# A join of triangular inverses in 64x64 quarters with SBUF copies, and a changed order of projection, tanh, silu and transfers

## The edit

- The join works on 64x64 quarters. For batch entries 0 and 1 the operands stay where they are, for 2 and 3 SyncE copies them to the other half of the partitions (`LJ`, `XJ`), and their products go to the other half of the bank. Each half of the join has four products over 64 rows, where it had four over 128 rows.
- `YJ` is copied as 128x128 instead of 64x256, the last copy (`join`) as two of 64x128.
- SyncE issues these three transfers around the gather, ahead of the feed-forward weights.
- TensorE: five parts of projection 2 (c > 0), or all of it and the first part of the output product (c = 0), stand ahead of `y_join`.
- ScalarE: the second tanh stands ahead of `join`. VectorE: the first silu stands ahead of the recursion, and for c > 0 the first tap of convolution 2 ahead of the additions to x.
- Products, waits and signals that do nothing in the first or last chunk of a head are left out, and counts are adapted (`chained`, `carried`).

```diff
+def chained(n):
+
+    return n - n // CH
+
...
+            def turned_join(n, q):
+
+                past(sp, "x21_done", n)
+                past(sp, "LT_ready", B * n + B)
+                sp.dma_start(LJ[HB:P, :, :], LT[q][0:HB, 2:B, HB:P]).then_inc(s["halves_in"], 16)
+
+            def halves(n):
+
+                past(sp, "X_ready", 7 * n + 5)
+                sp.dma_start(XJ[HB:P, :, :], X[0:HB, 0, 2:B, :]).then_inc(s["halves_in"], 16)
+                past(sp, "X_ready", 7 * n + 6)
+                sp.dma_start(XJ[0:HB, :, :], XT[HB:P, 2:B, HB:P]).then_inc(s["XTJ_in"], 16)
...
+                if st.recur:
+                    turned_join(st.n, st.p)
                 if st.turn:
                     gather(st)
+                if st.recur:
+                    halves(st.n)
+                if st.turn:
                     for i in done_jobs(st, 0):
                         next_weights(i + 1)
...
             def y_join(st):
                 hold(pe, s["X_ready"], 7 * st.n + 7)
-                for i in range(B):
-                    last = nc.tensor.matmul(lev[HB:P, 2 * P + i * HB:2 * P + (i + 1) * HB], LT[st.p][:, i, HB:P], X[:, 0, i, :], start=True, stop=True)
+                past(pe, "halves_in", 32 * st.n + 32)
+                for i in range(2):
+                    at = slice(2 * P + i * HB, 2 * P + (i + 1) * HB)
+                    nc.tensor.matmul(lev[HB:P, at], LT[st.p][0:HB, i, HB:P], X[0:HB, 0, i, :], start=True, stop=True)
+                    last = nc.tensor.matmul(lev[0:HB, at], LJ[HB:P, i, :], XJ[HB:P, i, :], start=True, stop=True)
                 last.then_inc(s["yps_done"], 1)
 
             def x_join(st):
                 hold(pe, s["Y_ready"], 2 * st.n + 2)
-                for i in range(B):
-                    last = nc.tensor.matmul(lev[0:HB, 2 * P + i * HB:2 * P + (i + 1) * HB], YJ[:, i, :], XT[:, i, HB:P], start=True, stop=True)
+                past(pe, "XTJ_in", 16 * st.n + 16)
+                for i in range(2):
+                    at = slice(3 * P + i * HB, 3 * P + (i + 1) * HB)
+                    nc.tensor.matmul(lev[0:HB, at], YJ[HB:P, i, :], XT[HB:P, i, HB:P], start=True, stop=True)
+                    last = nc.tensor.matmul(lev[HB:P, at], YJ[0:HB, i, :], XJ[0:HB, i, :], start=True, stop=True)
                 last.then_inc(s["x21_done"], 1)
...
                     turn(1)
                     x_32(st)
                     proj(1, 5, 6)
-                    proj(2, 0, 6)
+                    for part in range(4):
+                        proj(2, part, 6)
+                    turn(2)
+                    proj(2, 4, 6)
+                    proj(2, 5, 6)
+                    if len(units(n)) == 1:
+                        output(st, 0, 1)
                 else:
...
                     proj(1, 5, 6)
+                    for part in range(5):
+                        proj(2, part, 6)
...
                 y_join(st)
                 if c:
-                    proj(2, 0, 6)
-                past(pe, "W_ready", B * n + 2)
-                pair_of(st, "qs_done", 0, 4, lambda i: qry[0:DK, i, :], lambda i: S[:, i, :], product=c > 0)
-                turn(2)
-                if c == 0:
-                    for part in (1, 2, 3):
-                        proj(2, part, 6)
+                    proj(2, 5, 6)
+                if c:
+                    past(pe, "W_ready", B * carried(n) + 2)
+                    pair_of(st, "qs_done", 0, 4, lambda i: qry[0:DK, i, :], lambda i: S[:, i, :])
+                if c:
+                    turn(2)
+                elif len(units(n)) == 1:
+                    past(pe, "E_ready", n + 2)
+                    output(st, 1, 2)
+                    turn(3)
                 x_join(st)
+                past(pe, "PT_ready", n + 1)
                 if c:
-                    proj(2, 1, 6)
-                past(pe, "PT_ready", n + 1)
-                pair_of(st, "qs_done", 1, 7, lambda i: qry[0:DK, i, :], lambda i: S[:, i, :], product=c > 0)
-                turn(3)
+                    pair_of(st, "qs_done", 1, 7, lambda i: qry[0:DK, i, :], lambda i: S[:, i, :])
+                if c or len(units(n)) != 1:
+                    turn(3)
...
                 def join():
                     past(a, "x21_done", n + 1)
-                    nc.scalar.activation(XT[0:HB, :, HB:P], lev[0:HB, 2 * P:].rearrange("p (b t) -> p b t", b=B), ACT.Copy).then_inc(s["XT_ready"], 1)
+                    for h in range(2):
+                        last = nc.scalar.activation(XT[0:HB, 2 * h:2 * h + 2, HB:P], lev[h * HB:(h + 1) * HB, 3 * P:].rearrange("p (b t) -> p b t", b=2), ACT.Copy)
+                    last.then_inc(s["XT_ready"], 1)
...
-                                 (R_, copy_yj), (R_, lambda: read_qs(0)), (T_, lambda: tokens(st, 2)), (R_, join), (R_, lambda: read_qs(1)),
+                                 (R_, copy_yj), (R_, lambda: read_qs(0)), (T_, lambda: tokens(st, 2)), (P_, lambda: tanh(st, 1)), (R_, join), (R_, lambda: read_qs(1)),
                                  (T_, lambda: tokens(st, 3)), (n == NS - 1, lambda: copies(1)), (n == NS, lambda: exponential(1)),
-                                 (P_, lambda: tanh(st, 1)), (P_, lambda: tap0(st, 2)), (True, lambda: heads(1)), (T_, lambda: jobs(1)), (T_, norms), (True, lambda: heads(2)), (R_, lambda: gate_tanh(0)),
+                                 (P_, lambda: tap0(st, 2)), (True, lambda: heads(1)), (T_, lambda: jobs(1)), (T_, norms), (True, lambda: heads(2)), (R_, lambda: gate_tanh(0)),
...
-                                 (R_, lambda: w_pair(0)), (R_, lambda: w_pair(1)), (n == 0, set_mask), (True, lambda: lows(0)), (O_, gated), rec(0), rec(1),
-                                 rec(2), rec(3), (P_, lambda: silu(st, 0)), rec(4), (O_, low), (P_, lambda: conv(st, 1, 1)), (P_, lambda: conv(st, 1, 2)),
+                                 (R_, lambda: w_pair(0)), (R_, lambda: w_pair(1)), (n == 0, set_mask), (True, lambda: lows(0)), (O_, gated), (P_, lambda: silu(st, 0)), rec(0), rec(1),
+                                 rec(2), rec(3), rec(4), (O_, low), (P_, lambda: conv(st, 1, 1)), (P_, lambda: conv(st, 1, 2)),
                                  (P_, lambda: conv(st, 1, 3)), rec(5), rec(6), (True, lambda: lows(1)), (P_, lambda: silu(st, 1)), rec(7),
-                                 (one, lambda: add_x(0)), rec(8), (one, lambda: add_x(1)), rec(9), (P_, lambda: conv(st, 2, 1)), rec(10),
+                                 (P_ and c > 0, lambda: conv(st, 2, 1)), (T_ and c > 0, lambda: recursion(8)), (one, lambda: add_x(0)),
+                                 (T_ and c == 0, lambda: recursion(8)), (T_ and c > 0, lambda: recursion(9)), (one, lambda: add_x(1)),
+                                 (T_ and c == 0, lambda: recursion(9)), (P_ and c == 0, lambda: conv(st, 2, 1)), rec(10),
```

More of the change, by code:

```diff
@@ L92 @@
     L_moved rec_done Xb_ready X_stored XT_stored X_loaded XT_loaded block_in
+    halves_in XTJ_in
     ks_done qs_done W_ready qs_read yps_done Y16_ready Y_ready xps_done X_ready x21_done XT_ready
@@ L115, in delta_tiles @@
         "Y32": sb("Y32", [P, B, HB // 2]),
-        "YJ": sb("YJ", [P, B, HB]),
+        "YJ": sb("YJ", [P, 2, HB]),
         "X": sb("X", [P, 2, B, HB]),
@@ L625, in stage_delta_rule @@
         onT = [sb(f"onT{q}", [P, 2 * 6, P], F16) for q in range(2)]
+        LJ = sb("LJ", [P, 2, HB])
+        XJ = sb("XJ", [P, 2, HB])
         ones = sb("ones", [P, P])
@@ L877, in step @@
                 if st.recur:
-                    past(pool, "su_done", 2 * n)
+                    past(pool, "su_done", 2 * chained(n))
                     if n == 0:
                         pool.wait_ge(s["set_done"], 1)
-                    for i in range(B):
+                    for i in range(B if c < CH - 1 else 0):
                         nc.gpsimd.tensor_scalar(K2[:, i, :], tok[st.p][:, i, K_AT:K_AT + DK], Em[st.p][:, i, P - 1:P], None,
@@ L1023, in gates @@
                         pe.wait_ge(s["wg_ready"], st.k + 1)
-                    past(pe, "qs_read", B * n + 2 * pair + 2)
+                    past(pe, *(("qs_read", B * carried(n) + 2 * pair + 2) if st.c else ("gate_ready", 2 * n - 1)))
                     if pair and len(units(n)) == 2:
@@ L1034, in gates, with pair_of @@
                     last.then_inc(s["gate_done"], 1)
[L1036 to L1040, removed]
+            def pair_of(st, done, pair, at, lhsT, rhs, rows=P):
                 for i in range(2):
@@ L1044, in pair_of, with output @@
                 last.then_inc(s[done], 1)
-            def output(st):
+            def output(st, lo=0, hi=4):
                 n = st.n
                 for e, u in enumerate(units(n)):
+                    if not lo <= 2 * e + 1 or not 2 * e < hi:
+                        continue
                     past(pe, f"onT_in{u % 2}", 16 * (u // 2 + 1))
@@ L1053, in output @@
                     for i in range(2):
+                        if not lo <= 2 * e + i < hi:
+                            continue
```

(84 more changed lines are left out.)

## The program it belongs to

```python
def step(S, inp):
    q_t, k_t, v_t, g_t, b_t = inp
    S = S * jnp.exp(g_t)[..., None, None]
    kv = jnp.einsum('bhk,bhkv->bhv', k_t, S)
    delta = (v_t - kv) * b_t[..., None]
    S = S + jnp.einsum('bhk,bhv->bhkv', k_t, delta)
    o = jnp.einsum('bhk,bhkv->bhv', q_t, S)
    return (S, o)
_, o = jax.lax.scan(step, S0, xs)                  # B, T, H, DK, DV = 4, 512, 16, 96, 192
o = o * rsqrt(mean(o * o) + EPS) * norm_weight * silu(hidden @ Wg)
return o.reshape(B, T, VAL_DIM) @ Wo               # q, k, v come from a 4-tap causal convolution and silu
```

## Baseline

| | before |
|---|---|
| time, median of 3 | 2225.74 us (2225.25 to 2231.46) |
| profiled execution: time, span | 2227.09 us, 2225.3 us |
| TensorE (PE) busy | 2124.3 us, 95% |
| VectorE (DVE) busy | 1909.2 us, 86% |
| ScalarE (ACT) busy | 1372.9 us, 62% |
| GpSimd (POOL) busy | 1042.6 us, 47% |
| granted TensorE clock, mean | 0.98 |

### Profiler output for the unedited kernel

One profiled execution on the slowest core, in us unless ns is written; L12 is line 12 of the kernel. 1 busy time (PEld: TensorE's weight loads), 2 busy tenths in 40 slices (PEclk: granted clock), 3 DMA queues, 4 the chain that ended last, 5 costly groups with the idle time before them and its releaser, 6 DMA issues. The chain is left out here.

```text
span 2225.3 us, 58497 instructions
## 1 busy us (share of the span) xinstructions
PE 2124.3 (95%) x21537; PEld 1485.9 (67%) x21560; DVE 1909.2 (86%) x4323; ACT 1372.9 (62%) x3891; POOL 1042.6 (47%) x1539
## 2 busy tenths in 40 slices
PE   5899999999999999999999999999999998868998
PEld 3576777777777777777777777777777765744544
DVE  8999988888889898989898989898999885467786
ACT  5566666666666667676776767766656554214665
POOL 2546454544445454545354545454535352125554
PEclk9999999999999999999999999999999999888999
DMA  5122333333333234433343443332232222140000
GB/s 140 51 70 75 85 84 82 85 85 86 85 81 85 71 84 95 95 87 95 90 95 92 94 94 95 94 76 67 61 68 52 58 52 55 28 168 6 22 22 29
DMA packets 455177, 169.17 MB, mean 76 GB/s; under 512 B 378310, under 2 KB 433894, under 8 KB 454380
## 3 DMA queue, kind: packets, MB, share of 16 engines
q1 hardware_dynamic: 454892, 165.43, 30.7%
HBM read 83.30 MB, written 56.90 MB: 63 GB/s over the span
## 5 line engine op out<-in xcount | busy, mean ns | idle before, releaser
L1494 DVE SCALAR_TENSOR_TENSOR d_y<-bank,d_cw,d_y 128x508 f32<-128x508 f32 (+2 forms) x576 | 421.8, 732 | 9.5 <-ACT d_y L1256 1.3
L853 POOL TENSOR_SCALAR d_ms<-d_sso 128x4 f32<-128x4 f32 x64 | 14.6, 228 | 524.9 <-ACT d_junk L1395 524.9
L800 POOL TENSOR_TENSOR d_Gm<-cst,gh 128x512 f16<-128x512 f32 x128 | 131.1, 1045 | 189.3 <-DVE d_ohl L1661 189.3
L1667 DVE SCALAR_TENSOR_TENSOR x<-bank,x 128x512 f32<-128x512 f32 x128 | 88.1, 689 | 139.6 <-PE bank L1067 139.6
L836 POOL TENSOR_TENSOR d_V<-d_tok,d_kinv 128x640 f32<-128x640 f32 (+1 forms) x128 | 109.7, 878 | 176.6 <-DVE d_prod L1583 170.1
L1263 ACT ACTIVATE d_th<-d_y 128x512 f32<-128x512 f32 x192 | 121.4, 632 | 113.6 <-DVE d_y L1500 88.9
L1256 ACT ACTIVATE d_y<-bank,d_cw 128x512 f32<-128x512 f32 x192 | 131.0, 683 | 66.1 <-PE bank L919 63.7
L883 POOL TENSOR_SCALAR d_K<-d_tok,d_Em 128x96 f32<-128x96 f32 x256 | 156.0, 624 | 0.1
L1305 ACT ACTIVATE d_tok<-bank 128x384 f32<-128x384 f32 x256 | 125.7, 491 | 39.4 <-PE bank L935 35.6
L1385 ACT ACTIVATE d_Dl<-bank 128x384 f32<-128x384 f32 x128 | 62.3, 491 | 123.5 <-PE bank L1043 123.5
L1380 ACT ACTIVATE d_thg<-bank 128x384 f32<-128x384 f32 x128 | 62.2, 486 | 119.7 <-PE bank L1031 119.7
(11 more groups left out here) (337 smaller groups left out, 6542.1 us busy)
## 6 DMA issues: line engine op xcount, KB each, us to landing
normed<-d_ohl SPq DMA_DIRECT2D x64, 384.0 KB, 3.7
lt_blocks<-d_LT SPq DMA_DIRECT2D x64, 256.0 KB, 2.9
d_fw<-turned_gate_w SPq DMA_DIRECT2D x32, 256.0 KB, 3.1
d_X<-x_blocks SPq DMA_DIRECT2D x128, 64.0 KB, 2.4
d_XT<-x_blocks SPq DMA_DIRECT2D x128, 64.0 KB, 2.4
d_fw<-turned_val_w SPq DMA_DIRECT2D x32, 256.0 KB, 3.2
d_fw<-turned_out_w SPq DMA_DIRECT2D x32, 256.0 KB, 2.7
d_st<-in_L_attn_Wg_dram SPq DMA_DIRECT2D x16, 384.0 KB, 4.0
```

Of the source, the lines that this page charges most:

```text
L800: nc.gpsimd.tensor_tensor(Gm[:, w, :, :], over(U, 1, B), over(gh[:, w, n, :], 2, P), ALU.mult).then_inc(s["Gm_ready"], 1)
L1494: nc.vector.scalar_tensor_tensor(out=yy[:, :, tap:], in0=pp[:, :, 0:P - tap], scalar=cw[:, ds(st.kp, 1), t, 3 - tap], in1=yy[:, :, tap:], ...
L1667: nc.vector.scalar_tensor_tensor(out=xs, in0=bank[(6, 5, 7, 4)[i]][:, :], scalar=1.0 / (SO * SW), in1=xs, op0=ALU.mult, op1=ALU.add).then_ ...
```

## Forecast, written ahead of the run

The prediction took TensorE to bound the stretch where the change acts. Join -32, waits -11 and copies +12 summed to -31 us, giving 2195 us, between 2172 and 2222; faster by over 0.3% at 0.83.

## Measured

The edit saved 1.4% of the run time.

| | before | after |
|---|---|---|
| time, median | 2226.04 us (2225.25 to 2231.46) | 2196.51 us (2194.32 to 2200.14) |
| ratio, 95% interval | | 0.986 (0.9848 to 0.9873) |
| profiled execution: time, span | 2227.09 us, 2225.3 us | 2197.16 us, 2195.4 us |
| TensorE busy | 2124.3 us | 2103.4 us |
| VectorE, ScalarE, GpSimd busy | 1909.2, 1372.9, 1042.6 us | 1905.2, 1363.2, 999.2 us |

The change makes the kernel 29.5 us faster, 1.4%.

A forecast was written before the change was run, and what follows sets the result against it.

The forecast's parts named there:

- The forecast's term for the join: Both join halves in each of 64 steps: 0.35 us instead of 0.61 by paired opposite quarters, 32 us saved.
- The waits in a head's first step: TensorE's idle time before each join half, about 0.35 us, over 16 steps: 11 us, covered by work moved ahead.
- the empty handshakes: Signals and waits without a product, skipped by the change; the prediction said skipping them gives nothing of its own.
- The charge for the copies: Join operand copies in the 48 other steps fit narrowly, landing at 1032.6 at best; 0.25 us a step, 12 us added.
- Moving tanh and silu give nothing of their own: Claim that the new places of tanh and silu in the other engines' lists bring no time by themselves.
- the other engines' order matters only where it makes TensorE wait: Premise for 1000 to 1400 us, where TensorE is busy for 397.61 of 400 us.

## Review

### Why the prediction was right

The forecast was 2195 us, and 2196.51 us was measured. Point by point:

- **The main cause of the gain: the join's products run in two opposite quarters of the array at the same time.** The forecast put half a join at 0.35 us instead of 0.61 and the sum at 32 us. Measured is 0.38 us, the median of 64 steps for both halves, 0.23 saved twice, 29.4 us of TensorE's time. With the join put back alone the kernel took 2215.6 us instead of 2196.5: 19.1 us of the 29.4 reach the time. The other 10 were lost in the first four and the last steps, where TensorE waits for other engines anyway, in a few first steps of heads, and in a later start. And with products over 64 rows in one quarter, half a join stayed at 0.61 us and the kernel took 2216.7 us. So it is the overlap and not the smaller operand. The forecast's term for the join was too large by 13 us: 3 of them because a half took 0.38 and not 0.35 us, the other 10 because it counted every step as bound by TensorE. In the Trainium skill, TensorEngine Tiling (Array Packing), section Tiling Modes, says that different tiles can load weights and multiply in parallel, and that a change of mode drains the engine; its section Overview gives up to 2x for 64. The trace agrees with the first, 0.38 against 0.61 us, which is 1.6x; the drain was not measured by itself.
- **The waits in a head's first step.** Forecast: TensorE idles 0.35 us before each half of the join, 0.7 us in 16 steps, 11 us, and the projections moved ahead cover it. With the new orders and the old join such a step is 0.56 us shorter, and the kernel took 2215.6 us, 11.6 less than before. The kind is right and the sum is close, but the parts are others. The second half's wait was taken as the first's, 0.27 us, and was 0.20. Of the 0.56 us, 0.23 are gained before the join, where two signals without a product and a wait are gone from TensorE's list (the empty handshakes of the first chunk of a head): the stretch from the step's first product to its first transposition took 2.19 us in both profiled kernels that have them and 1.96 in all six that don't (medians of 15 heads). So leaving them out does give something of its own, about 3.7 us in 16 steps by this estimate, where the forecast put nothing. And of the 12 us of the span only 7 come from steps 4 to 59; the first four steps and steps 60 to 62 give 3 us each, for which the forecast had no term, and the rest of the span takes 1 back.
- **The charge for the copies.** Forecast: 0.25 us in 48 steps, 12 us, because the copy to the other partitions seemed to land at 1032.6 for a join due at 1033. It wasn't paid: those steps became 0.42 us shorter where the join alone gives 0.46, and in the middle of the kernel TensorE doesn't wait for the copies; it does so once, 1.5 us, in step 62. The copy took 1.8 us instead of the 2.4 us of a transfer twice as large. The step that failed here was to take the larger transfer's time for a copy of 32 KB. The margin is real and narrow, though: with the copies issued behind the feed-forward weights the kernel took 2204.4 us, and with the quarters in the old order of work 2278.0 us, with 1.2 to 1.6 us of waiting for the copy in a step.
- **"Moving tanh and silu give nothing of their own" was wrong as a reading of the change.** In the kernel before, TensorE didn't wait for them at the join. But the new order of TensorE does both halves of the join 4.2 to 4.4 us later in a head's first step (the first half 10.75 instead of 6.52 us behind the step's first product), and ScalarE's list then holds the tanh behind the join's copy. With this tanh put back alone, the kernel took 2231.3 us: a head's first step grew from 25.85 to 28.65 us, and 34.7 us, more than the whole gain, were lost. The sum came out right because the change makes the move. The forecast said that the other engines' order matters only where it makes TensorE wait, which holds, but it looked for such waits in TensorE's old order alone. With VectorE's old list as well the kernel took 2239.8 us; what VectorE's moves give by themselves was not tried.
- **What went the other way, unforeseen.** A few first steps of heads stayed long. In step 20 of 64 TensorE waits for VectorE's gate near the end (its timeline, start and duration first):

```profile
663.56 1.54 PE L1073 MATMUL bank<-d_Dl,d_K 128*96 128x192 f32 x8 [0.87 <-DVE d_gate L1651]
```

A head's first step became 1.0 us shorter as a rule; steps 20 and 52 became 0.23 and 0.08 us longer, and step 4 only 0.40 shorter, which leaves 2.9 us out. In step 20 SyncE issued the gather's store at 643.86 and could issue what follows it only at 648.20, where this took 2.3 us four steps later; VectorE idled 0.4 us there, and one of its products took 1.90 us instead of 1.01. Why was not tested. From step 63 to the end the kernel needs 2.6 us more than before. Among the eight profiled kernels this stretch takes 318.0 to 319.3 us in three, after among them, and 316.2 to 316.8 in five, one of which is after with two transfers moved. It goes with the granted clock of the stretch, on average 0.90 in the three and 0.91 in the five, and not with the edits; what sets that clock was not tested. So the terms were off and the sum wasn't: 32 for the join was 19, 11 for the waits was 12 with the handshakes in it, and the charge of 12 hardly came. That 2195 is so close to 2196.5 is in good part luck.

The copies of after, by transfer (600 to 1750 us: KB each, median us to landing), and their place in a step, ScalarE's copy first and SyncE's issues behind:

```profile
d_LJ<-d_LT SPq DMA_DIRECT2D x41, 32.0 KB, 3.2
...
d_XJ<-d_X SPq DMA_DIRECT2D x41, 32.0 KB, 1.8
```

```profile
1013.13 0.27 ACT L1385 ACTIVATE d_X<-bank 32x128 f32<-32x128 f32 x1
```

```profile
1013.47 0.51 SPq L767 DMA_DIRECT2D d_XJ<-d_X  x1
...
1014.67 0.59 SPq L725 DMA_DIRECT2D ternary<-d_ft  x1
1015.31 0.43 SPq L727 DMA_DIRECT2D d_fw<-turned_val_w  x1
```

X is written from 1013.13 to 1013.40, XJ goes out at 1013.47 ahead of the ternary store and the weights, and would land near 1015.3, 0.9 us ahead of the join at 1016.24.

### What to carry to other kernels

Products that use a quarter of the array should stand beside products that use the opposite one; to shrink an operand without that gave nothing here, and a copy to the other partitions is cheap only where independent work of its length stands in front of it. When work is moved on the bounding engine, go through the lists of the other engines for what now stands behind the moved result: with the tanh in its old place ScalarE, 69% busy from 1000 to 1400 us, held up TensorE, which bounds the stretch, by one instruction in the wrong place. In a queue that issues one transfer at a time, the one with a deadline goes first.

### What the runs showed of the hardware that wasn't expected

- Eight fp32 instructions of 64 columns took 0.61 us over 128 rows and 0.61 us over 64 rows in one quarter, but 0.38 us in two quarters, not half of 0.61.
- Two signals without a product and a wait, left out of TensorE's list, gave 0.23 us in a head's first step (2.19 to 1.96 us), though the profile shows no engine that TensorE waited for there.
- SyncE's own time for an issue is not small here: 0.31 us for the load of Lb, 0.5 to 0.6 us for most 32 KB copies between partitions, up to 1.85 us for an LJ copy (1.81 for the one issued at 640.51). The LJ copy took 3.2 us to land, XJ, equally large, 1.8 us.
